# Another order of the stages on all four engines, and register-addressed DMAs for the conditioning of blocks 2 to 7

## The chip, the cores and the metric

One core of a Trainium2 chip runs one program. The engines are TensorE (PE), VectorE (DVE), ScalarE (ACT), GpSimd (POOL) and the DMA queue of SyncE (SP); each runs its own list of instructions in order and waits on semaphores for the others. The metric is the time of one execution in microseconds on the device; less is better.

## The reference, cut to what matters

`x` has 64 sequences of 32 rows and 256 columns: 2048 rows. The float work is done to float32 accuracy.

```python
x = x + attn(cond(x, itok_B_1_198, cond_weights))        # cond: 'bct,bcd->bdt' with weights[state of b], 32 x 32
#   attn(h): xn = layernorm(h) * gamma + beta; z, gate = split(xn @ W_in.T)          # 2 x 512 columns
#            o = z*sigmoid(clip z) * softmax(-dt) * silu(clip gate);  o @ W_out.T + h
x = x + ffn(cond2(x, W, A, Bm, scalings, itok_B_0_6))    # cond2: x@W.T + scaling * (x@A[i].T)@Bm[i].T
#   ffn(y): rows quantised to int8 by their absolute maximum, int matmul, rescaled, + bias
```

## The kernel before, in words

The 2048 rows are cut into 8 blocks of 256 rows (2 tiles of 128 rows, 8 sequences). A block passes these stages, named as in the code: `mix` (the conditioning, a matmul with a block-diagonal 128x128 matrix `wdiag` for each tile, four 32x32 weights on its diagonal), `head_stats`, `inverse_std`, `normalise`, `xn_transpose`, `xn_affine`, `xn_high`, `xn_low` (layer norm, transposed, split into a high and a low part), `w_in_gate` and `w_in_z` for two pairs of 128-column chunks, the clips, sigmoids and products between them (`gate_clip`, `gate_sigmoid`, `gate_silu`, `z_clip`, `z_sigmoid`, `z_silu`, `combine`), `o_high` and `o_low`, `w_out` for each pair, `residual`, then the second half: `x1_transpose`, `x1_high`, `x1_low`, `lora_a`, `project`, `lora_mask`, `lora_b`, `row_scale`, `q_round`, `q_transpose`, `q_copy`, `ffn`, `rescale` and `finish`. Each float matmul is three: high by high, high by low, low by high. So a call of `w_in_gate`, `w_in_z` or `w_out` for one pair of one block is 12 matmuls of 256 columns.

The order is written out by hand. After a prologue for block 0, each engine runs `turn(i)` for i = 1 to 7, a fixed list in which the first half of block i, the second half of blocks i-1 and i-2 and the layer norm of block i+1 are laced, and then a written-out end. PE opens with `keep_warm`, matmuls whose result nobody reads.

The conditioning weights come by `gather` on POOL: one indirect DMA for each of 16 tiles fetches 128 rows of 32 floats by an index for each partition (`widx`, made by DVE), four before block 0 and two in each turn. For block 0 DVE, for later blocks POOL (`diagonal`), multiplies what came with a mask and so fills the block-diagonal matrix. ACT's queue loads the four quarters of W_in and block 1 of x once the first gather has landed; SP waits for the gathers of block 1 (`in_wcond[1]`) before it loads everything else. PE's list has `mix(1)` ahead of the first `w_in_gate(0, 0)`, and `mix(1)` needs the gathers of tiles 2 and 3.

Of the kernel before, what the change touches and what calls it, by code (L numbers as in the profile page):

```python
# [18 lines left out]
PER_TILE = P // CH  # L19
ADAPTERS, RANK = 8, 16  # L20
# [16 lines left out]
def build(nc, t_in, out):  # L37
# [6 lines left out]
    with ctx:  # L44
# [5 lines left out]

        def bank(name):
# [86 lines left out]
        in_wcond = [None] + [sem(f"in_wcond{b}") for b in range(1, BLOCKS)]  # L138
        diag_done = sem("diag_done")
        out_done = sem("out_done")  # L140

        idx_f, idx_done = sem("idx_f"), sem("idx_done")
        consts, warm_set = sem("consts"), sem("warm_set")
        dt_min, dt_exp, dt_inv, dt_w = sem("dt_min"), sem("dt_exp"), sem("dt_inv"), sem("dt_w")
        winhi_done, winlo_first, winlo_done = sem("winhi_done"), sem("winlo_first"), sem("winlo_done")
        wouthi_done, woutlo_done, hi_w, lo_w = (
            sem("wouthi_done"), sem("woutlo_done"), sem("hi_w"), sem("lo_w"))
        mask_f, lmask_done, wq_done = sem("mask_f"), sem("lmask_done"), sem("wq_done")

        diag0_done, h0_ps, st0_done, mv0_done, ve0_done, rstd0_done = (  # L150
# [11 lines left out]
            sem("g_ps"), sem("z_ps"), sem("gclip_done"), sem("gsig_done"), sem("gsilu_done"))  # L162
        zclip_done, zsig_done, zsilu_done = sem("zclip_done"), sem("zsig_done"), sem("zsilu_done")
        o_done, ohi_done, olo_done, o_ps = sem("o_done"), sem("ohi_done"), sem("olo_done"), sem("o_ps")

        x1_done, x1t_ps, x1hi_done, x1lo_done = (
# [47 lines left out]
        def _(sp):  # L214
            def row(name):
                return t_in[name].rearrange("(a d) -> a d", a=1)

            sp.dma_start(cond[:, :], t_in["cond"]).then_inc(in_cond, 16)
# [23 lines left out]
        def _(pe):  # L242
# [13 lines left out]
            def xn_transpose_first(t):  # L256
                pe.wait_ge(xn0_done, t + 1)
                for k in range(KD):
                    last = nc.tensor.transpose((bank_o, bank_z[1])[t][:, 0, k * P:(k + 1) * P],
                                               xn[:, t, k * P:(k + 1) * P], ident[:, :])  # L260
                last.then_inc(xnt0_ps, 1)

            def mix(b):
                pe.wait_ge(in_x[b], 16)
                pe.wait_ge(diag_done, b)
                if b > 1:
                    pe.wait_ge(xnlo_done, b - 1)
# [20 lines left out]
            def w_in_gate(b, p):  # L288
# [4 lines left out]
                if b == 0 and p == 0:  # L293
                    pe.wait_ge(winlo_first, 1)
                elif b == 0:
                    pe.wait_ge(winlo_done, 2 * p)
                w_in(bank_g[p][:, 0, :], b, p, 0, 0)
                w_in(bank_g[p][:, 1, :], b, p, 0, 1).then_inc(g_ps, 1)

            def w_in_z(b, p):  # L300
                if b == 0:
                    pe.wait_ge(winlo_done, 2 * p + 1)
                else:
                    pe.wait_ge(o_done, PAIRS * (b - 1) + p + 1)
                first = w_in(z_part(b, p, 0), b, p, 1, 0)
                if halved(b, p):
                    first.then_inc(z_ps, 1)
                    pe.wait_ge(gclip_done, PAIRS * BLOCKS)
                w_in(z_part(b, p, 1), b, p, 1, 1).then_inc(z_ps, 1)
# [8 lines left out]
            def w_out(b, p):  # L318
                if b == 0:
                    pe.wait_ge(woutlo_done, p + 1)  # L320
                elif p == 0:
                    pe.wait_ge(x1_done, b)
                pe.wait_ge(olo_done, PAIRS * b + p + 1)
                for w in (2 * p, 2 * p + 1):
                    if w % 2 and halved(b, p):
                        pe.wait_ge(olo_done, PAIRS * b + p + 2)
                    for t in range(TILES):
                        last = w_out_part(b, w, t, w == CHUNKS - 1)
                        if w == CHUNKS - 1 and (b == LAST or t == TILES - 1):
                            last.then_inc(o_ps, 1)  # L330

# [9 lines left out]
            def lora_a(b, n=0):  # L341
                u = parts(b)[n]
                if b == 0:
                    pe.wait_ge(lo_w, 2)
# [47 lines left out]
            def keep_warm(count, m):  # L392
                for _ in range(count):
                    mm(bank_g[1][:, 0, 0:P], m, m, start=True, stop=True)

            def turn(i):
                w_in_gate(i, 0)
                if has(i - 2):
                    lora_b(i - 2)
                if i == 1:  # L400
                    w_out(0, 0)
                if has(i + 1):
                    mix(i + 1)
                w_in_z(i, 0)
                w_out(i - 1, 1)
                if has(i - 2):
                    q_transpose(i - 2)
                w_in_gate(i, 1)
                if i == LAST:
                    x1_transpose(i - 1)  # L410
                    ffn(i - 2)
                    w_in_z(i, 1)
                    w_out(i, 0)
                else:
                    w_in_z(i, 1)
                    x1_transpose(i - 1)
                    xn_transpose(i + 1)
                    if has(i - 2):
                        ffn(i - 2)
                    w_out(i, 0)  # L420
                lora_a(i - 1)
                project(i - 1)

            pe.wait_ge(warm_set, 1)
            keep_warm(14, warm[:, :])
            mix_first(0)
            mix_first(1)
            pe.wait_ge(in_ident, 16)
            keep_warm(4, ident[:, :])
            xn_transpose_first(0)  # L430
            keep_warm(4, ident[:, :])
            xn_transpose_first(1)
            mix(1)
            keep_warm(4, ident[:, :])

            w_in_gate(0, 0)
            w_in_z(0, 0)
            xn_transpose(1)
            w_in_gate(0, 1)
            w_in_z(0, 1)  # L440
            for i in range(1, BLOCKS):
                turn(i)
            w_out(LAST, 1)
            x1_transpose(LAST, 0)
            x1_transpose(LAST, 1)
            lora_b(LAST - 1)
            lora_a(LAST, 0)
            project(LAST, 0)
            lora_a(LAST, 1)
            lora_b(LAST, 0)  # L450
            q_transpose(LAST - 1)
            project(LAST, 1)
            lora_b(LAST, 1)
            ffn(LAST - 1)
            q_transpose(LAST, 0)
            ffn(LAST, 0)
            q_transpose(LAST, 1)
            ffn(LAST, 1)

        @block.vector  # L460
        def _(dve):
            def diagonal_first(t):
                dve.wait_ge(in_wcond0[t], 16)
# [47 lines left out]
            def x_plus_h(b):  # L511
                nc.vector.tensor_tensor(xrow[:, b], bank_h[:, :, :], xrow[:, b], ALU.add).then_inc(xh_done, 1)
# [6 lines left out]
            def gate_clip(b, p):  # L519
                dve.wait_ge(g_ps, PAIRS * b + p + 1)  # L520
                nc.vector.tensor_scalar(gclip[:, p], bank_g[p][:, :, :], 15.0, -15.0,  # L521
                                        ALU.min, ALU.max).then_inc(gclip_done, 1)

            def z_clip(b, p):
                dve.wait_ge(z_ps, PAIRS * b + p + 1)
                nc.vector.tensor_scalar(zclip[:, p], bank_z[p][:, :, :], 15.0, -15.0,
                                        ALU.min, ALU.max).then_inc(zclip_done, 1)

            def z_silu(b, p):
                dve.wait_ge(zsig_done, PAIRS * b + p + 1)  # L530
# [5 lines left out]
                last.then_inc(zsilu_done, 1)  # L536

            def combine(b, p):
                n = PAIRS * b + p + 1
                dve.wait_ge(gsilu_done, n)  # L540
                dve.wait_ge(zsilu_done, n)
                nc.vector.tensor_tensor(o[:, p], bank_z[p][:, :, :], gsilu[:, p], ALU.mult).then_inc(o_done, 1)  # L542

            def z_clip_half(c):
                n = PAIRS * BLOCKS + c
                dve.wait_ge(z_ps, n)
                nc.vector.tensor_scalar(zclip[:, 1, c, :], z_part(LAST, 1, c), 15.0, -15.0,
                                        ALU.min, ALU.max).then_inc(zclip_done, 1)

            def z_silu_half(c):  # L550
                n = PAIRS * BLOCKS + c
                w = CHUNKS - 2 + c
                dve.wait_ge(zsig_done, n)
                nc.vector.scalar_tensor_tensor(
                    out=z_part(LAST, 1, c), in0=z_part(LAST, 1, c), scalar=dtw[:, w:w + 1], in1=zsig[:, 1, c, :],
                    op0=ALU.mult, op1=ALU.mult).then_inc(zsilu_done, 1)

            def combine_half(c):
                n = PAIRS * BLOCKS + c
                if c == 0:  # L560
                    dve.wait_ge(gsilu_done, n)
                dve.wait_ge(zsilu_done, n)
                nc.vector.tensor_tensor(o[:, 1, c, :], z_part(LAST, 1, c), gsilu[:, 1, c, :],
                                        ALU.mult).then_inc(o_done, 1)

            def residual(b, n=0):
                u = parts(b)[n]
                dve.wait_ge(o_ps, b + 1 + n)
# [58 lines left out]
            def win_low(p, half):  # L627
                dve.wait_ge(winhi_done, 2 * p + half + 1)
                nc.vector.tensor_tensor(win_lo[:, p, half], win[:, p, half], win_hi[:, p, half].bitcast(F32),  # L629
                                        ALU.subtract).then_inc(winlo_done, 1)  # L630

            def low_weights(n, lo, w, hi):
                dve.wait_ge(hi_w, n)
                nc.vector.tensor_tensor(lo[:, :, :], w[:, :, :], hi[:, :, :].bitcast(F32),
                                        ALU.subtract).then_inc(lo_w, 1)

            def adapter_mask():
# [452 lines left out]
```

## Time and profile before

| | |
|---|---|
| runs | 156.35, 156.65 and 154.31 us; median 156.35 us |
| profiled execution | 156.72 us |
| its span, first to last instruction | 154.9 us |
| around the span | 1.8 us |
| PE, DVE, POOL, ACT busy | 132.9, 107.4, 94.3, 72.8 us |

Busy PE time is that of matmuls as the profile models their ends. The granted clock of PE is given as a share of full speed (1.00 is 2.4 GHz, 0.50 is 1.2 GHz).

### The profile page before, as it was taken

What the parts mean: (1) busy time and instruction counts of PE and PEld (TensorE: products, weight loads), DVE (VectorE), ACT (ScalarE), POOL (GpSimd) and SP (SyncE); (2) the same over time, 40 slices, a digit from 0 to 9 for tenths busy, and PEclk for the clock granted to TensorE, in tenths of its full rate; (3) what the DMA queues carried; (4) which work ended last, traced back from release to release, by engine and by line L of the source; (5) the groups of instructions that cost most, each with busy time, mean ns of one, the idle gap of its engine ahead of it and who ended that gap; (6) DMA issues with size and microseconds to landing.
All of it is one profiled execution on the core that took longest, in us unless ns stands there. A gap on an engine that the chain in (4) does not pass through costs nothing.

```text
span 154.9 us, 2543 instructions
## 1 busy us (share of the span) xinstructions
PE 132.9 (86%) x970; PEld 124.4 (80%) x970; DVE 107.4 (69%) x231; ACT 72.8 (47%) x138; POOL 94.3 (61%) x110
## 2 busy tenths in 40 slices
PE   7848867799579999999899999999999997969840
PEld 7737846788569998999899999989998996968610
DVE  0236757759764878797858886788678887645494
ACT  1416275531571268346815763494177435511530
POOL 2386373598665646885988587958636661581060
PEclk9977995999968999999999999999999999999997
DMA  3236798000000000020020002000200020002004
GB/s 98 58 117 238 240 265 273 4 0 6 4 4 0 8 2 0 14 67 1 0 72 8 0 0 68 12 0 2 72 0 0 0 68 4 0 0 68 0 0 135
DMA packets 7483, 7.41 MB, mean 48 GB/s; under 512 B 1456, under 2 KB 6576, under 8 KB 7472
## 3 DMA queue, kind: packets, MB, share of 16 engines
q1 hardware_dynamic: 5392, 5.35, 10.8%
q10 hardware_dynamic: 1568, 1.65, 3.3%
q0 software_dynamic: 512, 0.26, 1.0%
q8 instruction: 7, 0.11, 0.3%
q14 instruction: 4, 0.03, 0.1%
HBM read 5.16 MB, written 2.10 MB: 47 GB/s over the span
## 4 chain that ended last, share of the span: by engine, by line
DVE 28%; PE 23%; POOL 20%; ACT 15%; DMA 6%; issue 6%; ACTq 0%; DVEq 0%; POOLq 0%
POOL wcond L923 6%; POOL o_lo L963 6%; DVE ps_z L533 4%; POOL gsilu L959 3%; DMA wcond<-in_wcond,widx 3%; DVE o L542 3%; PE ps_y L368 3%; ACT xn L775 3%; DVE yscale L597 3%; DMA cols<-in_cols 3%; DVE ymax L594 2%; PE ps_o L246 2%; POOL rstd L952 2%; ACT o_hi L800 2%; ACT gsig L792 2%
## 5 line engine op out<-in xcount | busy, mean ns | idle before, releaser
L963 POOL TENSOR_TENSOR o_lo<-o,o_hi 128x512 fp32r<-128x512 f32 x15 | 19.4, 1295 | 22.1 <-ACT o_hi L800 22.1
L959 POOL TENSOR_TENSOR gsilu<-gclip,gsig 128x512 f32<-128x512 f32 x16 | 20.6, 1290 | 3.0 <-ACT gsig L792 2.9
L246 PE MATMUL ps_g<-xnt_hi,win_hi 128*128 128x256 f32 x66 | 19.8, 300 | 1.8 <-DVE win_lo L629 1.8
L923 POOL DMA_INDIRECT wcond<-in_wcond,widx x16 | 16.6, 1035 | 7.8 <-DMA cols<-in_cols 4.2
L246 PE MATMUL ps_o<-wout_hi,o_hi 128*128 128x256 f32 x60 | 18.1, 302 | 2.7 <-POOL o_lo L963 2.7
L246 PE MATMUL ps_z<-xnt_hi,win_hi 128*128 128x256 f32 x62 | 19.0, 307 | 0.6 <-DVE win_lo L629 0.6
L792 ACT ACTIVATE gsig<-gclip 128x512 f32<-128x512 f32 x16 | 10.1, 633 | 19.1 <-DVE gclip L521 19.1
L248 PE MATMUL ps_g<-xnt_hi,win_lo 128*128 128x256 f32 x66 | 19.1, 289 | 0.0
L247 PE MATMUL ps_g<-xnt_lo,win_hi 128*128 128x256 f32 x66 | 19.0, 288 | 0.0
L533 DVE SCALAR_TENSOR_TENSOR ps_z<-ps_z,dtw,zsig 128x256 f32<-128x256 f32 x30 | 13.2, 486 | 6.2 <-ACT zsig L796 6.2
L247 PE MATMUL ps_o<-wout_lo,o_hi 128*128 128x256 f32 x60 | 17.4, 291 | 0.0
L248 PE MATMUL ps_z<-xnt_hi,win_lo 128*128 128x256 f32 x62 | 17.4, 281 | 0.0
L248 PE MATMUL ps_o<-wout_hi,o_lo 128*128 128x256 f32 x60 | 17.4, 290 | 0.0
L247 PE MATMUL ps_z<-xnt_lo,win_hi 128*128 128x256 f32 x62 | 17.4, 280 | 0.0
L521 DVE TENSOR_SCALAR gclip<-ps_g 128x512 f32<-128x512 f32 x16 | 10.9, 684 | 8.7 <-PE ps_g L248 8.7
L800 ACT CAST o_hi<-o 128x512 fp32r<-128x512 f32 x15 | 9.3, 620 | 14.4 <-DVE o L542 14.3
L986 POOL TENSOR_TENSOR f<-f,fbias 128x512 f16<-128x512 f32 x7 | 9.1, 1294 | 10.5 <-DVE f L610 10.5
L246 PEld LDWEIGHTS ps_o<-wout_hi,o_hi 128*128 128x128 f32 x60 | 11.8, 196 | 4.3 <-issue 4.2
L246 PEld LDWEIGHTS ps_g<-xnt_hi,win_hi 128*128 128x128 f32 x66 | 13.0, 196 | 2.0 <-DVE win_lo L629 2.0
L247 PEld LDWEIGHTS ps_g<-xnt_lo,win_hi 128*128 128x128 f32 x66 | 13.1, 198 | 0.0
L248 PEld LDWEIGHTS ps_g<-xnt_hi,win_lo 128*128 128x128 f32 x66 | 13.0, 197 | 0.0
L246 PEld LDWEIGHTS ps_z<-xnt_hi,win_hi 128*128 128x128 f32 x62 | 11.7, 189 | 1.3 <-DVE win_lo L629 1.1
(162 smaller groups left out, 386.2 us busy)
## 6 DMA issues: line engine op xcount, KB each, us to landing
xrow<-in_x SPq DMA_DIRECT2D x7, 256.0 KB, 5.5
out<-xrow SPq DMA_DIRECT2D x7, 256.0 KB, 2.1
win<-in_win ACTq DMA_DIRECT2D x4, 256.0 KB, 4.4
wout<-in_wout SPq DMA_DIRECT2D x1, 512.0 KB, 3.9
dtrow<-in_dt ACTq DMA_DIRECT2D x1, 256.0 KB, 3.9
wcond<-in_wcond,widx POOLq DMA_INDIRECT x16, 2.5
xrow<-in_x ACTq DMA_DIRECT2D x1, 256.0 KB, 3.7
wc<-in_wc SPq DMA_DIRECT2D x1, 256.0 KB, 4.5
```

What stands on the lines that cost most here:

```text
L246: mm(dst, stat[0], mov[0], start=start, stop=False, **kw)
L247: mm(dst, stat[0], mov[1], start=False, stop=False, **kw)
L248: return mm(dst, stat[1], mov[0], start=False, stop=stop, **kw)
L368: last = mm(y_bank(b, u)[:, t, :], xam[:, t * P:(t + 1) * P], lb[:, :], start=False, stop=True, skip_group_check=True)
L521: nc.vector.tensor_scalar(gclip[:, p], bank_g[p][:, :, :], 15.0, -15.0, ALU.min, ALU.max).then_inc(gclip_done, 1)
L533: last = nc.vector.scalar_tensor_tensor(out=bank_z[p][:, c, :], in0=bank_z[p][:, c, :], scalar=dtw[:, w:w + 1], in1=zsig[:, p, c, :], op0= ...
L792: nc.scalar.activation(gsig[:, p], gclip[:, p], ACT.Sigmoid).then_inc(gsig_done, 1)
L800: nc.scalar.copy(o_hi[:, p], o[:, p]).then_inc(ohi_done, 1)
L923: nc.gpsimd.indirect_dma_start(wcond[:, t, :], None, t_in["wcond"], bass.IndirectOffsetOnAxis(ap=widx[:, t:t + 1], axis=0))\
L959: nc.gpsimd.tensor_tensor(gsilu[:, p], gclip[:, p], gsig[:, p], ALU.mult).then_inc(gsilu_done, 1)
L963: nc.gpsimd.tensor_tensor(o_lo[:, p], o[:, p], o_hi[:, p].bitcast(F32), ALU.subtract).then_inc(olo_done, 1)
L986: nc.gpsimd.tensor_tensor(f16[:, b % 2], f1[:, b % 2], fbias[:, :].rearrange("p (o d) -> p o d", o=1).broadcast_to([P, TILES, D]), ALU.add ...
```

## The change

Every engine gets a written-out list in place of `turn`; the stages themselves compute what they computed, and PE runs the same 26 `keep_warm` matmuls, 18 of them ahead of `mix_first(0)` and 8 between `mix(1)` and `w_in_gate(0, 0)`. Many semaphores that counted both pairs are split by pair, and waits are added where the new order needs them.

The conditioning matrices of blocks 2 to 7 are no longer gathered. POOL clears them first of all (`clear_diagonals`, one memset of 128x1536 floats), DVE clamps a row of 64 states (`dma_states`), and SP, for each of 48 sequences, loads the state into a register (`value_load`) and issues a DMA of 32x32 floats from the address worked out from it straight onto the diagonal. Blocks 0 and 1 are still gathered; `gathers` no longer waits for `in_cols`, and POOL's `diagonal` is left for block 1 alone. The first loads move from ACT's queue to SP's, the first quarter of W_in ahead of the wait; SP no longer waits for the gathers of block 1. The low part of the first quarter of W_in moves from POOL to DVE.

```diff
             sp.dma_start(xrow[:, 0], x_dram[0]).then_inc(in_x[0], 16)
-            sp.wait_ge(in_wcond[1], 16 * TILES)
+            sp.dma_start(win[:, 0, 0], t_in["win"][:, 0, 0]).then_inc(in_win[0][0], 16)
+            sp.wait_ge(in_wcond0[0], 16)
+            sp.dma_start(xrow[:, 1], x_dram[1]).then_inc(in_x[1], 16)
+            sp.dma_start(win[:, 0, 1], t_in["win"][:, 0, 1]).then_inc(in_win[0][1], 16)
+            sp.dma_start(win[:, 1, 0], t_in["win"][:, 1, 0]).then_inc(in_win[1][0], 16)
+            sp.dma_start(win[:, 1, 1], t_in["win"][:, 1, 1]).then_inc(in_win[1][1], 16)
             sp.dma_start(wout[:, :, :], t_in["wout"]).then_inc(in_wout, 16)
             sp.dma_start(xrow[:, 2], x_dram[2]).then_inc(in_x[2], 16)
+            sp.wait_ge(zeroed, 1)
+            sp.wait_ge(state_done, 1)
+            conditioning(2)
             sp.dma_start(wc[:, :, :], t_in["wc"]).then_inc(in_wc, 16)
             sp.dma_start(la[:, :, :], t_in["la"]).then_inc(in_la, 16)
...
             sp.dma_start(xrow[:, 3], x_dram[3]).then_inc(in_x[3], 16)
+            conditioning(3)
             sp.dma_start(wq8[:, :, :], t_in["wq"]).then_inc(in_wq, 16)
...
             for b in range(4, BLOCKS):
                 sp.dma_start(xrow[:, b], x_dram[b]).then_inc(in_x[b], 16)
+                conditioning(b)
+            def conditioning(b):
+                for n in range(b * TILES * PER_TILE, (b + 1) * TILES * PER_TILE):
+                    of = sp.value_load(state[0:1, n:n + 1], min_val=0, max_val=STATES - 1)
+                    t, j = n // PER_TILE, n % PER_TILE
+                    part = slice(j * CH, (j + 1) * CH)
+                    sp.dma_start(wdiag[part, t, part], wcond_dram[of]).then_inc(in_wdiag[b], 16)
```

PE's new list, cut to the opening, one turn of the middle and the end, several calls on a line (before: the functions above):

```diff
+            warm_up(); keep_warm(4); mix_first(0); mix_first(1); xn_transpose_first(0); xn_transpose_first(1)
+            mix(1); keep_warm(4); keep_warm(4)
+            w_in_gate(0, 0); w_in_gate(0, 1); xn_transpose(1); w_in_z(0, 0); w_in_z(0, 1); mix(2)
+            w_in_gate(1, 0); w_in_z(1, 0); w_in_gate(1, 1); w_out(0, 0); w_out(0, 1); w_in_z(1, 1)
+            x1_transpose(0); xn_transpose(2); w_out(1, 0); lora_a(0); project(0); lora_b(0); mix(3)
...
+            w_in_gate(4, 0); lora_b(2); mix(5); w_in_z(4, 0); w_in_z(4, 1); q_transpose(2); w_out(3, 1)
+            w_in_gate(4, 1); x1_transpose(3); ffn(2); xn_transpose(5); w_out(4, 0); lora_a(3); project(3)
...
+            w_out(6, 0); lora_a(5); project(5); lora_b(5); w_in_gate(7, 0); w_in_z(7, 0); w_in_gate(7, 1)
+            w_out(6, 1); w_in_z(7, 1); q_transpose(5); x1_transpose(6); ffn(5); w_out(7, 0); w_out(7, 1)
+            lora_a(6); project(6); x1_transpose(7, 0); x1_transpose(7, 1); lora_b(6); lora_a(7, 0); lora_a(7, 1)
+            project(7, 0); lora_b(7, 0); q_transpose(6); project(7, 1); lora_b(7, 1); ffn(6)
+            q_transpose(7, 0); q_transpose(7, 1); ffn(7, 0); ffn(7, 1)
```

DVE's new list in its opening and in block 1 (`ffn_weights` waits for `in_wq`, the load behind `conditioning(3)` on SP):

```diff
+            normalise_first(1); x_plus_h_first(1); win_low(0, 0); affine_second(); xn_low_first(0)
+            head_stats(1); xn_low_first(1); win_low(1, 0); x_plus_h(1); gate_clip(0, 0); win_low(0, 1)
+            win_low(1, 1); x_plus_h_first(0); gate_clip(0, 1); z_clip(0, 0); xn_low(1); z_clip(0, 1)
...
+            residual(0); z_clip(1, 1); ffn_weights(); x1_low(0); wc_low(); adapter_mask(); lora_mask(0)
```

ACT and POOL have lists of the same kind. On ACT `la_high` and `wc_high` stand between the stages of block 0; on POOL the indirect DMAs and all `diagonal`s but one are gone.

## Rows read from the trace of the kernel before

**Rows 1.** The page: busy time by engine; the chain of waits by engine.

```profile
PE 132.9 (86%) x970; PEld 124.4 (80%) x970; DVE 107.4 (69%) x231; ACT 72.8 (47%) x138; POOL 94.3 (61%) x110
...
DVE 28%; PE 23%; POOL 20%; ACT 15%; DMA 6%; issue 6%; ACTq 0%; DVEq 0%; POOLq 0%
```

**Rows 2.** Windows, whole span by stage: us, busy us (instructions), PE clock, DMA share, GB/s.

```profile
17.77:44.05 26.28, 19.76 (x139) 17.79 (x138) 19.75 (x36) 13.01 (x26) 19.12 (x23) 0.94 0.33 104
44.05:122.65 78.60, 77.40 (x601) 74.80 (x601) 60.98 (x128) 42.19 (x78) 54.73 (x63) 0.98 0.06 16
93.14:107.80 14.66, 14.42 (x117) 13.93 (x115) 11.68 (x26) 8.32 (x16) 11.79 (x14) 1.00 0.07 21
...
122.65:150.00 27.35, 23.00 (x172) 20.10 (x170) 17.57 (x41) 11.07 (x22) 10.92 (x11) 1.00 0.06 20
150.00:154.90 4.90, 0.00 (x0) 0.00 (x0) 2.69 (x5) 0.00 (x0) 1.20 (x1) 0.83 0.32 107
```

**Rows 3.** Timeline of the opening: start us, us, engine, line, out<-in, count [idle].

```profile
1.04 5.98 PE L394 MATMUL ps_g<-warm 128*128 128x128 f32 x28 [1.04 <-DVE warm L683]
...
6.10 1.18 POOL L923 DMA_INDIRECT wcond<-in_wcond,widx  x1 [4.21 <-DMA cols<-in_cols]
...
8.71 0.34 ACTq L883 DMA_DIRECT2D win<-in_win  x1
...
10.08 1.02 POOL L923 DMA_INDIRECT wcond<-in_wcond,widx  x1 [0.30 <-issue]
...
15.25 0.62 POOL L929 TENSOR_TENSOR wdiag<-wcond,cols 128x256 f32<-128x256 f32 x1 [0.81 <-DMA wcond<-in_wcond,widx]
...
16.02 1.10 PE L269 MATMUL ps_h<-xrow,wdiag 128*128 128x256 f32 x4 [1.30 <-POOL wdiag L929]
...
16.96 1.05 PE L394 MATMUL ps_g<-ident 128*128 128x128 f32 x8
...
17.16 0.76 DVE L504 BATCH_NORM_STATS2 stats<-ps_h 128x6 f32<-128x256 f32 x2 [0.73 <-PE ps_h L269]
...
17.77 0.37 PE L246 MATMUL ps_g<-xnt_hi,win_hi 128*128 128x256 f32 x1
```

**Rows 4.** Waits of PE, 17.7 to 44.1: us, times, longest.

```profile
PE ps_o L246 <- POOL o_lo L963: 2.1, 3, 1.1
PE ps_g L246 <- DVE win_lo L629: 1.8, 1, 1.8
```

**Rows 5.** Windows of the two slow-clock stretches and of what precedes them.

```profile
23.79:27.37 3.58, 2.93 (x13) 2.64 (x13) 2.84 (x5) 1.63 (x4) 1.72 (x2) 0.55 0.76 259
44.05:47.50 3.45, 3.45 (x16) 3.45 (x17) 2.52 (x6) 1.60 (x4) 1.09 (x1) 0.51 0.02 5
...
20.18:23.79 3.61, 1.58 (x12) 1.14 (x11) 2.11 (x3) 3.46 (x8) 2.34 (x3) 0.97 0.89 237
40.20:44.05 3.85, 1.09 (x9) 0.89 (x9) 3.17 (x6) 3.02 (x7) 2.65 (x5) 1.00 0.00 0
```

**Rows 6.** DMA queues, packets: 12 to 13 us; then the gathers', 14 to 15.2 us.

```profile
q10 hardware_dynamic: 185, 0.32, 92.5%
q0 software_dynamic: 22, 0.01, 3.8%
...
q0 software_dynamic: 20, 0.01, 2.5%
```

**Rows 7.** SP's issues: line L232 (ns min/median/max); W_q's, us to landing.

```profile
L232 SPq DMA_DIRECT2D xrow<-in_x x4: 434/470/2115, 19.9 to 21.4; - x4
...
wq<-in_wq SPq DMA_DIRECT2D x1, 64.0 KB, 3.9
```

**Rows 8.** Timeline of the end: a step of DVE, PE's last matmuls.

```profile
149.23 0.96 DVE L621 TENSOR_TENSOR f<-f,fbias 128x256 f16<-128x256 f32 x1
...
149.60 0.39 PE L388 MATMUL ps_z<-wqb,qt 128*128 128x256 bf16 x2 [0.57 <-ACT qt L827]
```

More of the change, by code:

```diff
@@ L390, in ffn, with keep_warm @@
                 last.then_inc(f_ps, 1)
-            def keep_warm(count, m):
+            def keep_warm(count):
                 for _ in range(count):
[L394 to L422, printed above, removed]
@@ L446, in _ @@
[L446 to L458, printed above, removed]
+            mix(2)
+            w_in_gate(1, 0)
+            w_in_z(1, 0)
+            w_in_gate(1, 1)
+            w_out(0, 0)
@@ new lines, in _ @@
+            w_out(0, 1)
+            w_in_z(1, 1)
+            x1_transpose(0)
+            xn_transpose(2)
+            w_out(1, 0)
+            lora_a(0)
+            project(0)
+            lora_b(0)
+            mix(3)
+            w_in_gate(2, 0)
+            w_in_z(2, 0)
+            w_in_gate(2, 1)
+            w_out(1, 1)
+            q_transpose(0)
+            w_in_z(2, 1)
+            xn_transpose(3)
+            x1_transpose(1)
+            ffn(0)
+            w_out(2, 0)
+            lora_a(1)
@@ new lines, in _ @@
+            project(1)
+            w_in_gate(3, 0)
+            lora_b(1)
+            mix(4)
+            w_in_z(3, 0)
+            w_in_z(3, 1)
+            q_transpose(1)
+            w_out(2, 1)
+            w_in_gate(3, 1)
+            x1_transpose(2)
+            ffn(1)
+            xn_transpose(4)
+            w_out(3, 0)
+            lora_a(2)
+            project(2)
+            w_in_gate(4, 0)
+            lora_b(2)
+            mix(5)
+            w_in_z(4, 0)
+            w_in_z(4, 1)
@@ new lines, in _ @@
+            q_transpose(2)
+            w_out(3, 1)
+            w_in_gate(4, 1)
+            x1_transpose(3)
+            ffn(2)
+            xn_transpose(5)
+            w_out(4, 0)
+            lora_a(3)
+            project(3)
+            w_in_gate(5, 0)
+            lora_b(3)
+            mix(6)
+            w_in_z(5, 0)
+            w_in_z(5, 1)
+            q_transpose(3)
+            w_out(4, 1)
+            w_in_gate(5, 1)
+            x1_transpose(4)
+            ffn(3)
+            xn_transpose(6)
@@ new lines, in _ @@
+            w_out(5, 0)
+            lora_a(4)
+            project(4)
+            w_in_gate(6, 0)
+            lora_b(4)
+            mix(7)
+            w_in_z(6, 0)
+            w_in_z(6, 1)
+            q_transpose(4)
+            w_out(5, 1)
+            w_in_gate(6, 1)
+            x1_transpose(5)
+            ffn(4)
+            xn_transpose(7)
+            w_out(6, 0)
+            lora_a(5)
+            project(5)
+            lora_b(5)
+            w_in_gate(7, 0)
+            w_in_z(7, 0)
@@ new lines, in _ @@
+            w_in_gate(7, 1)
+            w_out(6, 1)
+            w_in_z(7, 1)
+            q_transpose(5)
+            x1_transpose(6)
+            ffn(5)
+            w_out(7, 0)
+            w_out(7, 1)
+            lora_a(6)
+            project(6)
+            x1_transpose(7, 0)
+            x1_transpose(7, 1)
+            lora_b(6)
+            lora_a(7, 0)
+            lora_a(7, 1)
+            project(7, 0)
+            lora_b(7, 0)
+            q_transpose(6)
+            project(7, 1)
@@ L742, in _ @@
-            row_scale(b, 0)
-            row_scale(b, 1)
-            rescale(b - 1)
-            rescale(b, 0)
+            gate_clip(1, 0)
+            z_clip(1, 0)
+            head_stats(2)
+            z_silu(1, 0)
+            gate_clip(1, 1)
+            combine(1, 0)
+            x_plus_h(2)
+            residual(0)
+            z_clip(1, 1)
+            ffn_weights()
+            x1_low(0)
+            wc_low()
+            adapter_mask()
+            lora_mask(0)
+            xn_low(2)
@@ new lines, in _ @@
+            x_plus_h(4)
+            z_clip(3, 0)
+            head_stats(4)
+            z_silu(3, 0)
+            combine(3, 0)
+            residual(2)
+            z_clip(3, 1)
+            gate_clip(3, 1)
+            z_silu(3, 1)
+            x1_low(2)
+            rescale(1)
+            xn_low(4)
+            lora_mask(2)
+            gate_clip(4, 0)
+            combine(3, 1)
+            row_scale(2)
+            x_plus_h(5)
+            z_clip(4, 0)
+            head_stats(5)
+            z_silu(4, 0)
@@ new lines, in _ @@
+            z_silu(5, 1)
+            x1_low(4)
+            rescale(3)
+            xn_low(6)
+            lora_mask(4)
+            gate_clip(6, 0)
+            combine(5, 1)
+            row_scale(4)
+            x_plus_h(7)
+            z_clip(6, 0)
+            head_stats(7)
+            z_silu(6, 0)
+            combine(6, 0)
+            residual(5)
+            z_clip(6, 1)
+            gate_clip(6, 1)
+            z_silu(6, 1)
+            x1_low(5)
+            rescale(4)
+            lora_mask(5)
@@ L889, in _ @@
+            loads()
+            decay()
             win_high(0, 0)
```

707 lines of the change are left out of this document (426 added, 281 removed).

## The prediction, made before the run

> **What bounds the kernel now.** The first two rows of the page contradict each other: the chain that ended last is spread over DVE, PE and POOL, as of a kernel held by latency, yet PE is busy 132.9 of 154.9 us [rows 1]. The windows by stage settle it, so read those before the chain [rows 2]. From 44.05 to 122.65 us PE is idle for 78.60 - 77.40 = 1.2 us: there it is the bound. A whole block with its clock at 1.00 takes 14.66 us, 14.42 of it busy, while DVE, POOL and ACT are busy 11.68, 11.79 and 8.32 us. A new order gains next to nothing there. What it can win lies outside: before the first `w_in_gate(0, 0)` (17.77 us, [rows 3]), between it and 44.05 (26.28 - 19.76 = 6.5 us idle), after `project(5)` ends at 122.65 (27.35 - 23.00 = 4.35 us idle, and 4.9 us with no PE at all). The waits of PE before 44.05 name `o_low` (2.1 us, three times) and the low parts of W_in (1.8 us) [rows 4]. Third, the clock: in two stretches it is granted about 0.5 [rows 5], that is 1.2 GHz for 2.4, with PE busy 2.93 and 3.45 us. That work would have taken half: 3.2 us lost. What went before was a thinly used PE (1.58 busy of 3.61 us, 1.09 of 3.85).
>
> I keep one frame: PE's work between the start G of `w_in_gate(0, 0)` and the end of `project(5)` holds the same calls in both orders. Before it takes 122.65 - 17.77 = 104.9 us, of which 6.5 + 1.2 = 7.7 us idle and 3.2 us the slow clock; 94.0 us are work. So the change is the sum of four terms: where G goes, how much idle time is left, how much slow clock, and the end.
>
> **Term 1, the opening: G from 17.77 to 20.3 us, +2.5.** `gathers` loses its wait for `cols` and starts some 0.6 us earlier (6.10 before, [rows 3]). The new memset stands ahead of it. Its cost is bounded by nothing below and, above, by six times the 128x256 product (0.62 us), 3.7 us; POOL idles 4.21 us there [rows 3], so nothing. DVE's two small steps on the states: from nothing to half a us, taken at nothing. The loads that ACT issued at 8.71 go out on SP at 8.1, with W_out and block 2 of x now right behind them: 1.8 MB where 1.3 MB ran (a quarter of W_in or a block of x is 0.26 MB). In the trace the last two gathers run beside the loads, 22 of their packets against 185 in one us, and the last 20 come after 14 us [rows 6]; the product on them starts at 15.25. With the earlier start and the longer load beside it I leave that where it is: `mix(1)` at 15.9 (14.5 to 17.5). After it come 8 `keep_warm`, where 4 stood, and G cannot come before them. A `keep_warm` takes 5.98 / 14 = 0.43 us at the program's start and (17.77 - 16.96) / 4 = 0.20 at full clock [rows 3]. So G = 15.9 + 0.95 + 1.6 = 18.5 at full clock, 15.9 + 1.7 + 3.4 = 21.0 at half. Between `mix_first(1)` and `mix(1)`, some 5 us, PE's new list has only four transposes, the ident `keep_warm`s that filled that stretch being gone. That is thinner than what preceded the falls of the clock [rows 5], so I take 20.3. DVE's new order, which puts `head_stats(1)` (0.76 us, [rows 3]) ahead of `xn_low_first(1)`, adds a wait for `mix(1)` to G, and the `keep_warm`s hide it; at full clock it would be level with them.
>
> **Term 2, idle time from G to `project(5)`: 7.7 to 1.7 us, -6.0.** I laid PE's new list end to end from G = 20.3 with 1.42 us for each call of 12 matmuls, and the other engines' lists against it. `w_in_gate(0, 1)` now fills the time in which the low part of the first z quarter is made, and block 1's gate and z come ahead of `w_out(0, 0)`, so that `o_low` is ready about 1 us before PE gets there. What is left: 0.1 to 0.2 us ahead of `w_in_z(0, 0)`, 0.5 to 0.7 ahead of `mix(2)` (which waits for `xn_low(1)`, behind two `win_low`s on DVE). In the middle each wait of PE has been met 0.1 to 2 us before; the tightest are `project(i-1)` on `rescale(i-2)` and `x1_transpose` on `residual`. I add 0.9 us for small misses there: 1.7. The 12 indirect DMAs taken off POOL (1.02 + 0.30 us each, [rows 3], 2.6 us a block) give nothing themselves, since PE is the bound; they pull `o_low` forward.
>
> **The register DMAs, at nothing while SP keeps ahead.** No row shows a register load, nor a DMA issued from a register's address. For load and issue together the nearest rows are SP's own issue, 0.47 us with a longest of 2.1 [rows 7], and an indirect DMA on POOL, 1.32. I take 0.95 (two issues' worth), between 0.47 and 2.1. Behind them on SP: after the first six loads (10.9 us) come `conditioning(2)`, five loads, `conditioning(3)`, and then W_q. It lands at 10.9 + 5 x 0.47 + 3.9 [rows 7] + 16 c = 17.15 + 16 c: 32.4 us at c = 0.95. DVE wants it at `ffn_weights`, by my walk at 37.5 us, and `x1_low(0)`, for which PE would wait, has 0.5 us to spare. So they are hidden up to c = 1.3. `mix(2)`, 27.2 in the walk, and `la_high` come later than their data at that c. By the Trainium skill ("DMA: Bandwidth & Descriptors", "Latency and other measured facts") a `tensor_load` costs at least some 600 ns; with the issue above that makes an estimate of c = 1.07 and W_q at 34.3 us, still in time. No run so far shows it.
>
> **Term 3, slow clock: 3.2 to 0.7 us, -2.5.** After G no gap of the walk comes near the thin stretches of [rows 5]. I keep 0.7 for a clock that recovers late.
>
> **Term 4, the end: -3.5.** From `project(5)` on, the new list has no step that waits for `rescale(5)` in front of `project(6)`, and `x1_transpose(6)` finds `residual(6)` done. My walk has the last `ffn` end 23.05 us after `project(5)`; with 0.85 for misses 23.9, where it was 27.35. The 4.9 us after it stay: `rescale`, `finish_last` (each step slowed beside POOL's last `finish`, as the 0.96 us step is, [rows 8]), the output DMA.
>
> Sum: 2.5 - 6.0 - 2.5 - 3.5 = -9.5. The profiled execution took 156.72 us, so 147.2; against the median of 156.35, 147.
>
> **The rivals.**
>
> A. The register DMAs become the bound of the opening. W_q lands late, `ffn_weights` stands in DVE's list with `x1_low(0)`, `xn_low(2)` and `z_silu(1, 1)` behind it, and PE stops at `lora_a(0)`. Each 0.1 us of c over 1.3 costs 1.6 us. At c = 1.5 that is 3 us, 150; from c = 1.9 nothing is gained, and at 2.1, SP's longest issue [rows 7], 17.15 + 33.6 - 38 = 12.7 us are lost: 160, slower than before. For it: 48 small transfers on one queue, each behind a load that must return first. Against it: SP's issues overlap their landing (0.47 us against 3.9), and of the four in that row the median is the short one. The Trainium skill says the same against the change in its own terms ("DMA: Bandwidth & Descriptors", "Rules for kernel authors"): gather many small transfers into a large one, for under 64 KB one pays mostly overhead. If that overhead were paid one after another, it would be this case; the rows of SP's issues speak against that. Chance 0.07 for the full case, 0.13 for a part of it (149 to 155).
>
> B. The gathers of block 1 starve longer behind 1.8 MB than behind 1.3: at 0.32 MB a us [rows 6] 1.6 us more or somewhat over, and `mix(1)` at 18. G becomes 22 to 23: 149 to 150. For it: their last packets came when the loads thinned out [rows 6]. Against it: others went through at full load. Chance 0.10.
>
> C. The fixed order stalls in the middle, where the walk has PE waits met by tenths: 0.5 us in each of 7 blocks and a spell of slow clock make 4 to 5 us: 151 to 152. For it: DVE's slack in a block is 14.66 - 11.68 = 3 us and its steps stretch beside POOL's [rows 8]. Against it: POOL is relieved by 2.6 us a block. Chance 0.15, a fifth of it worse than 153.2.
>
> D. The change does not do what it seems to: PE stays the bound, and what is won between G and 44 comes back as stalls before the end, where nothing but the end's 3.5 us is left: 153. Chance 0.05.
>
> **How the numbers follow.** My forecast (143.5 to 149) has 0.50, A 0.20, B 0.10, C 0.15, D 0.05. Low end: G at 18.5 and all misses spared, 147 - 1.8 - 0.9 - 0.85 = 143.5. High end: 153, which takes in B, most of C and half of A's part, and leaves out some 0.12 above and 0.05 below. A measurement of this kernel can hardly tell 2% (153.2 to 159.5) from no change. Faster by over 2%: the forecast, B, four fifths of C and half of A's part, rounded, 0.82; slower by over 2%: most of A's full case, 0.06; the rest, 0.12.
>
> **What would show it.** G near 20 with the clock below 1 just before it; PE's idle time from G to `project(5)` under 3 us; `w_out(0, 0)` with no wait; no wait of DVE for W_q; SP's register DMAs at most 1.3 us apart; last `ffn` about 24 us after `project(5)`. Wrong at once: a gap on DVE ahead of `ffn_weights`, `mix(2)` waiting for a DMA, or slow-clock windows in the middle.

## The result, and the profile after

The changed kernel takes 142.18 us (median of 4 runs, 141.86 to 142.95) against 156.49 (154.31 to 156.65) beside it: 0.916 of the time before, 95% interval 0.904 to 0.928. That is faster, as forecast, but by 14.3 us where 9.5 were summed up, and below the low end of the range (143.5). The profiled execution took 142.95 us with a span of 141.1, against 154.9.

The page of the kernel after: busy time by engine, the clock granted to TensorE in 40 slices, the chain that ended last.

```profile
PE 127.0 (90%) x970; PEld 121.2 (86%) x970; DVE 101.6 (72%) x234; ACT 72.6 (51%) x138; POOL 78.5 (56%) x92
...
PEclk9995559999999999999999999999999999999995
...
PE 80%; DMA 7%; DVE 5%; POOL 4%; issue 2%; ACT 1%; DVEq 0%; ACTq 0%; POOLq 0%
```

Against [rows 1] the chain has changed its nature: 80% of it is PE, where DVE, PE and POOL shared it. PE does the same 970 instructions in 127.0 us busy instead of 132.9. The slow clock that the prediction counted (3.2 us) is a part of these 5.9 us; for the rest it has no place.

Windows of the kernel after, in the frame of the prediction (from the first `w_in` to the end of `project(5)`, one block of it, from there to the last `ffn`, the rest): us, then busy us (instructions) of PE, PEld, DVE, ACT and POOL, clock, DMA share, GB/s.

```profile
21.29:112.63 91.34, 91.29 (x738) 89.74 (x738) 73.51 (x157) 54.32 (x101) 54.47 (x62) 1.00 0.13 37
70.11:84.29 14.18, 14.18 (x117) 13.93 (x115) 11.12 (x24) 8.02 (x15) 8.36 (x10) 1.00 0.12 38
112.63:136.13 23.50, 22.28 (x172) 20.04 (x170) 16.25 (x39) 10.72 (x22) 12.70 (x12) 1.00 0.07 23
136.13:141.10 4.97, 0.00 (x1) 0.00 (x0) 2.68 (x5) 0.00 (x0) 1.24 (x2) 0.62 0.32 106
```

The first row is the answer to the first two of [rows 2]: PE has no idle time left and the clock is 1.00, and the stretch takes 91.3 us. The prediction said that it holds 94.0 us of work. A block takes 14.18 us, not 14.66.

Timeline of the opening of the kernel after, for [rows 3]:

```profile
9.07 0.94 POOL L1193 DMA_INDIRECT wcond<-in_wcond,widx  x1 [0.30 <-issue]
...
15.49 0.62 POOL L1200 TENSOR_TENSOR wdiag<-wcond,cols 128x256 f32<-128x256 f32 x1 [3.80 <-DMA wcond<-in_wcond,widx]
...
16.25 2.05 PE L302 MATMUL ps_h<-xrow,wdiag 128*128 128x256 f32 x4 [3.25 <-POOL wdiag L1200]
...
18.09 3.44 PE L431 MATMUL ps_g<-warm 128*128 128x128 f32 x16
...
21.29 0.37 PE L275 MATMUL ps_g<-xnt_hi,win_hi 128*128 128x256 f32 x1
```

The last gather is issued at 9.07 us and its product starts at 15.49; `mix(1)` follows at 16.25 (15.9 forecast), at half clock (2.05 us instead of 1.10), the eight `keep_warm` as well (0.43 us each), and G is 21.29.

Timeline of SP after, for [rows 7] (the register DMAs of block 2, and W_q), and DVE's `ffn_weights`, a cast with no wait in front of it:

```profile
11.40 7.96 SPq L234 DMA_DIRECT2D wdiag<-in_wcond  x8
...
30.92 0.42 SPq L256 DMA_DIRECT2D wq<-in_wq  x1
```

```profile
38.05 0.42 DVE L763 CAST wqb<-wq 128x512 bf16<-128x512 int8 x1
```

Eight pairs of load and issue take (7.96 - 0.32) / 7 = 1.09 us each, 0.32 being one issue (the median of the 48); the six blocks lie between 1.08 and 1.18. No engine waits for one of them.

### The profile page after: what moved, and what is told of

Its sections match the earlier page's. It is cut to its first block, busy times and chain, and to the rows that moved or that the text cites. A ratio compares the mean times of both kernels' runs of the same rounds, so it can differ in the third digit from the quotient of the medians.

```text
span 141.1 us, 2836 instructions
## 1 busy us (share of the span) xinstructions
PE 127.0 (90%) x970; PEld 121.2 (86%) x970; DVE 101.6 (72%) x234; ACT 72.6 (51%) x138; POOL 78.5 (56%) x92
## 3 DMA queue, kind: packets, MB, share of 16 engines
q1 hardware_dynamic: 8544, 6.86, 15.9%
## 4 chain that ended last, share of the span: by engine, by line
PE 80%; DMA 7%; DVE 5%; POOL 4%; issue 2%; ACT 1%; DVEq 0%; ACTq 0%; POOLq 0%
PE ps_g L275 6%; PE ps_g L276 6%; PE ps_g L277 6%; PE ps_z L275 5%; PE ps_z L277 5%; PE ps_z L276 5%; PE ps_h L302 5%; PE ps_o L275 5%; PE ps_o L276 5%; PE ps_o L277 5%; DMA wcond<-in_wcond,widx 4%; PE ps_y L405 4%; DMA cond<-in_cond 3%; PE ps_y L275 2%; PE ps_y L276 2%; PE ps_y L277 2%
## 5 line engine op out<-in xcount | busy, mean ns | idle before, releaser
L275 PE MATMUL ps_g<-xnt_hi,win_hi 128*128 128x256 f32 x66 | 19.2, 290 | 0.0
L627 DVE TENSOR_SCALAR gclip<-ps_g 128x512 f32<-128x512 f32 x16 | 11.0, 685 | 10.6 <-PE ps_g L277 10.1
L276 PE MATMUL ps_g<-xnt_lo,win_hi 128*128 128x256 f32 x66 | 18.5, 280 | 0.0
L277 PE MATMUL ps_g<-xnt_hi,win_lo 128*128 128x256 f32 x66 | 18.5, 280 | 0.0
L275 PE MATMUL ps_z<-xnt_hi,win_hi 128*128 128x256 f32 x62 | 18.4, 297 | 0.0
L277 PE MATMUL ps_o<-wout_hi,o_lo 128*128 128x256 f32 x60 | 16.9, 282 | 0.0
L276 PE MATMUL ps_o<-wout_lo,o_hi 128*128 128x256 f32 x60 | 16.9, 281 | 0.0
L632 DVE TENSOR_SCALAR zclip<-ps_z 128x512 f32<-128x512 f32 x15 | 10.3, 687 | 3.1 <-PE ps_z L277 3.0
L275 PEld LDWEIGHTS ps_g<-xnt_hi,win_hi 128*128 128x128 f32 x66 | 12.5, 189 | 0.1
L276 PEld LDWEIGHTS ps_g<-xnt_lo,win_hi 128*128 128x128 f32 x66 | 12.4, 188 | 0.1
L276 PEld LDWEIGHTS ps_z<-xnt_lo,win_hi 128*128 128x128 f32 x62 | 11.7, 189 | 0.1
```

Of the source, the lines that this page charges most:

```text
L275: mm(dst, stat[0], mov[0], start=start, stop=False, **kw)
L276: mm(dst, stat[0], mov[1], start=False, stop=False, **kw)
L277: return mm(dst, stat[1], mov[0], start=False, stop=stop, **kw)
```

## The experiments

All compute the reference in full. Each was timed in turns with the kernel before, and the ratio with its interval is to that. The kernel before had medians of 154.34 to 155.99 us beside them and 156.49 beside the changed kernel, so a difference from the changed kernel is surest where the ratios show it as well.

**The two parts apart.** First the order without the register DMAs: the lists of the four engines as after, but POOL gathers blocks 2 to 7, with gathers and diagonals at the places in its turns where they stood before.

```diff
-            conditioning(b)            # SP, blocks 2 to 7
+            inverse_std(i + 1); diagonal(i + 2); ...; o_low(i, 1)    # POOL, turn i
+            gather(TILES * (i + 3)); gather(TILES * (i + 3) + 1)
```

> The order of after on all four engines, but blocks 2 to 7 are gathered and spread on POOL as before, and no register DMA is issued. If the order alone makes TensorE the bound (my theory), POOL carries its six pairs of gathers and six diagonals in the shade of TensorE, as it has room for them: 78.5 us of 141.1 are busy in the changed kernel. Expected 142 to 144 us, with no idle of TensorE in the middle. If it is POOL's relief that gives the gain (the rival), the gathers come back into the path: 148 us or more, with waits on what POOL makes (o_lo, gsilu, rstd).

Measured: 152.28 us, 0.985 (0.976 to 0.994). My theory falls. Two windows of this kernel (the frame, and one block) and a piece of its chain of waits (start us, us, what):

```profile
20.32:122.22 101.90, 95.26 (x740) 91.08 (x739) 73.45 (x158) 54.42 (x101) 70.83 (x82) 0.98 0.06 18
70.68:86.64 15.96, 14.85 (x115) 13.92 (x115) 10.94 (x25) 8.01 (x16) 13.66 (x16) 1.00 0.12 36
```

```profile
80.15 1.30 POOL o_lo L1227
...
81.60 1.04 POOL wcond L1187
...
82.94 0.94 POOL wcond L1187
...
83.91 1.31 POOL gsilu L1223
...
85.30 0.69 DVE o L647
85.99 0.61 DVE xrow L676
...
86.64 0.66 PE ps_a L368 x4
```

POOL is busy 13.66 of 15.96 us in this block (it holds two `finish`es; the next, with one, is 11.48 of 15.86), and two gathers (2.3 us) stand in its queue between an `o_lo` and the `gsilu` on which DVE's next product, the `residual` behind it and PE's `x1_transpose` hang. So in the new order POOL's queue is a link of the chain, and a block takes longer than before (14.66). That is about half of the 10.6 us by which the frame is longer than in the changed kernel. Most of the rest comes from one wait in the opening, at POOL's queue as well: `mix(2)` for its diagonal, behind two gathers, after which PE runs 3.26 us at 0.50 of the clock (29.84 to 33.10).

```profile
PE ps_h L298 <- POOL wdiag L1193: 3.1, 1, 3.1
```

Second, the register DMAs without the order:

```diff
             sp.dma_start(xrow[:, 2], x_dram[2])
+            conditioning(2)                # and 3 to 7, as after
-            gather(TILES * (i + 3)); gather(TILES * (i + 3) + 1); diagonal(i + 2)   # POOL
```

> The order of before on every engine, but blocks 2 to 7 conditioned by register DMAs, so that POOL is relieved. My theory: little, 152 to 156 us, because the stalls of the middle come from the order; only the waits on o_lo of the first two blocks may shrink. The rival (POOL's relief gives the gain): 149 us or less.

Measured: 155.29 us, 1.004 (0.998 to 1.010): nothing. The parts are worth -2.3 and +0.6 us alone by those ratios and -13 together.

**Is it the register DMAs, or the place of the gathers?** The same POOL gathers and diagonals, moved to where POOL idles in the trace of after (2.93 us ahead of the second `gsilu` of block 4; the diff is against the kernel with the order alone, one block of it):

```diff
             o_low(3, 1)
-            gather(12); gather(13)
             gate_silu(4, 0)
             inverse_std(5)
-            diagonal(6)
             o_low(4, 0)
+            gather(12); gather(13)
             gate_silu(4, 1)
+            diagonal(6)
             finish(2)
             o_low(4, 1)
```

> The order of after with the gathers and diagonals of blocks 2 to 7 on POOL, but set where POOL is idle in the changed kernel (2.3 us for a pair of gathers, behind the first o_lo of a block or its second gsilu, 0.6 us for the diagonals behind the next gsilu), not at the places of before. If only their place cost the 10 us of the run with the order alone, this comes near the changed kernel: 142 to 145 us. If POOL's time itself is what the order has no room for (the rival, the register DMAs are then a needed part of the change), 148 us or more.

Measured: 146.31 us, 0.950 (0.945 to 0.955), between the two. One wait of PE, behind two gathers in the opening, is what is left of it (waits of PE: us, times, longest; window behind the wait; chain of waits):

```profile
PE ps_a L368 <- DVE xrow L676: 3.0, 2, 2.5
...
39.67:44.00 4.33, 4.33 (x36) 4.25 (x37) 3.69 (x8) 3.42 (x7) 1.81 (x2) 1.00 0.02 4
```

```profile
32.14 1.29 POOL o_lo L1227
...
33.60 1.04 POOL wcond L1187
...
34.95 0.96 POOL wcond L1187
...
35.93 1.30 POOL gsilu L1223
```

So I moved these two as well, into POOL's free time ahead of its first `gsilu`:

```diff
             inverse_std(1)
             diagonal(2)
+            gather(6); gather(7)
             gate_silu(0, 0)
...
             gate_silu(0, 1)
+            diagonal(3)
             o_low(0, 0)
             o_low(0, 1)
-            gather(6); gather(7)
             gate_silu(1, 0)
             inverse_std(2)
-            diagonal(3)
```

> As the run with the gathers in POOL's gaps, but the two gathers of block 3 go into the one gap that is left in the opening (2.4 us ahead of the first gsilu, 21.7 to 24.1 us), and its diagonal behind the second gsilu, so that no gather stands between the o_lo of block 0 and the gsilu of block 1, where the run before lost 2.5 us and some clock. If register DMAs are worth only the places of these few instructions in POOL's queue: 142 to 143.5 us, as the changed kernel without one of them. If POOL's 17 us of gathers and diagonals cost something wherever they stand (the rival): 145 us or more again.

Measured: 142.91 us, 0.918 (0.909 to 0.927): the changed kernel's time (0.916) with not one register DMA. What they buy is that no place in POOL's queue has to be found.

**How near SP was to being late** (rival A). Each register load is made twice:

```diff
+                    sp.value_load(state[0:1, n:n + 1], min_val=0, max_val=STATES - 1)
                     of = sp.value_load(state[0:1, n:n + 1], min_val=0, max_val=STATES - 1)
```

> The changed kernel, with each register load on SP made twice (the first is not used), so that a sequence costs SP about 1.7 to 1.8 us in place of 1.13. The prediction's rival A then holds: W_q is issued at about 41 us and lands at about 44 us, behind the 38 us at which DVE asks for it, and the six blocks need 14 us of SP each, about the pitch of a block. Expected 146 to 150 us, with DVE waiting for W_q and mixes waiting for register DMAs. If SP had more room than I read from the trace (the rival), 142 to 143 us.

Measured: 148.57 us, 0.962 (0.956 to 0.969). Timeline of SP, the longest wait of DVE (36 to 44 us), and windows of this kernel:

```profile
11.64 12.14 SPq L235 DMA_DIRECT2D wdiag<-in_wcond  x8
...
39.92 0.42 SPq L257 DMA_DIRECT2D wq<-in_wq  x1
```

```profile
DVE wqb L764 <- DMA wq<-in_wq: 3.0, 1, 3.0
```

```profile
40.37:43.44 3.07, 0.00 (x0) 0.03 (x1) 1.62 (x3) 1.18 (x3) 1.26 (x1) 0.87 0.36 103
43.44:47.50 4.06, 4.06 (x19) 4.06 (x20) 3.08 (x8) 0.00 (x0) 0.00 (x0) 0.50 0.23 75
47.50:50.00 2.50, 2.50 (x10) 2.03 (x9) 0.94 (x2) 0.62 (x1) 1.27 (x1) 0.61 0.01 2
```

A pair now takes (12.14 - 0.32) / 7 = 1.69 us, and DVE waits 3.0 us for W_q, so the data would have been just in time at 1.69 - 3.0 / 16 = 1.50 (1.3 forecast). The stall is paid nearly twice: PE stops for 3.07 us, and then runs 6.56 us at 0.50 and 0.61 of the clock, which is 4.06 x 0.5 + 2.5 x 0.39 = 3.0 us lost. The mixes that I expected to wait for register DMAs did not.

**What a stall costs beyond its idle time.** PE waits 24 times within the frame, and once behind it, for the end of its own last matmul:

```diff
                 w_in(bank_g[p][:, 1, :], b, p, 0, 1).then_inc(g_ps[p], 1)
+                if 2 <= b <= 6:
+                    pe.wait_ge(g_ps[p], b + 1)
```

(the same behind `w_in_z` and `w_out(b, 1)`).

> The changed kernel, but TensorE waits 25 times (five times a block, blocks 2 to 6) for the end of its own last matmul before it goes on: each time its pipe runs empty, and no other engine is asked for more. My theory is that such a stall costs more than the idle time that the profile shows: 0.2 to 0.3 us each, 5 to 7.5 us in all (147 to 150 us), with far less idle shown on TensorE. The rival: a stall costs just the idle that is shown, so the rise is the added idle, and the busy time of TensorE stays at 127 us.

Measured: 149.24 us, 0.966 (0.957 to 0.976). The frame, and the first row that the waits view has for PEld (for PE it has none in the frame):

```profile
19.33:117.95 98.62, 97.14 (x740) 90.66 (x739) 73.49 (x158) 55.22 (x101) 55.39 (x64) 1.00 0.13 36
```

```profile
PEld ps_g L275 <- PE ps_o L277: 1.1, 4, 0.3
```

The frame grows by 98.62 - 91.34 = 7.28 us, 0.30 a wait, of which 97.14 - 91.29 = 5.85 us, 0.24 a wait, appear as busy time of PE, and 0.06 as idle time. In a stream the matmuls follow one another in less than they last in the profile (0.12 us against 0.28), so one that nothing follows shows its whole length as work. Timeline of PE, two matmuls of `w_in_z` and what comes behind a wait:

```profile
61.48 0.28 PE L276 MATMUL ps_z<-xnt_lo,win_hi 128*128 128x256 f32 x1
61.60 0.28 PE L277 MATMUL ps_z<-xnt_hi,win_lo 128*128 128x256 f32 x1
61.94 0.66 PE L420 MATMUL ps_y<-ident,qf 128*128 128x128 f32 x4
```

The start behind the wait comes 0.34 us after the last one in place of 0.12, and the first matmul behind it delays the next by some 0.06 to 0.11 more. The Trainium skill has a price for a part of that ("TensorE: Matmul & The Clock Gate", "Single matmul latency"): besides its columns a lone warm bf16 matmul takes some 166 ns. The 0.28 - 0.12 = 0.16 us of the last matmul agree with it, but an estimate from it alone, 24 x 0.166 = 4.0 us, is short of the 7.28 that the run shows.

**The end by itself.** After, with the lists of before from `project(5)` on, on all four engines:

```diff
             w_out(7, 0)
-            w_out(7, 1)
             lora_a(6)
             project(6)
+            w_out(7, 1)
             x1_transpose(7, 0)
```

(and the rest of the end likewise).

> The changed kernel, but from the last projection of block 5 on all four engines work in the order of before. If the end is worth what the two traces show (28.5 us against 32.3 from there to the end), this costs 3.8 us: 146 us. If the end is bound by TensorE's work in either order (the rival), 142 to 143 us.

Measured: 145.70 us, 0.942 (0.934 to 0.949), 3.5 us more than after. The longest of PE's waits in its end is the one that the prediction named, `project(6)` behind `rescale(5)`:

```profile
PE ps_y L275 <- DVE f L721: 1.3, 1, 1.3
```

**The opening.** Three kernels. One holds the clock with more dummy matmuls:

```diff
-            keep_warm(4)  mix_first(0) mix_first(1) xn_transpose_first(0) xn_transpose_first(1)
-            mix(1) keep_warm(4) keep_warm(4)
+            keep_warm(9)  mix_first(0) keep_warm(1) mix_first(1) keep_warm(6) xn_transpose_first(0)
+            xn_transpose_first(1) keep_warm(12) mix(1) keep_warm(5)
```

> The changed kernel, with more dummy matmuls of TensorE in its opening (9, 1, 6, 12 and 5 in the gaps between the stages, in place of 4 ahead and 8 behind), so that the clock doesn't fall to half between 11 and 21 us. The first mix of block 1 should take 1.05 us in place of 2.05 and the first matmul of w_in should start at about 18.7 us in place of 21.3. If TensorE is the bound from there to the end (my theory), the whole kernel gains that: 139 to 140 us. If what follows waits for something other than TensorE (the rival), 141 to 142 us.

Measured: 140.61 us, 0.913 (0.910 to 0.916). Its timeline:

```profile
15.82 1.10 PE L302 MATMUL ps_h<-xrow,wdiag 128*128 128x256 f32 x4 [0.48 <-POOL wdiag L1202]
...
18.37 0.39 PE L275 MATMUL ps_g<-xnt_hi,win_hi 128*128 128x256 f32 x1 [0.33 <-DVE xnt_lo L600]
```

G comes 2.9 us earlier and the span is 2.9 us shorter (138.2). The medians differ by 1.6 only: G of the unchanged opening is 19.33, 20.72 and 21.29 us in the three profiles that have it (the kernel with the drains, the one with the end of before, and after). By the ratios, 0.913 against 0.916 (0.904 to 0.928), the two kernels are not told apart, so the gain of this one rests on the profiled runs and the medians.

The next keeps dummy matmuls ahead of the first stages (9, 1, 6 and 6) and puts the first gate of block 0 ahead of `mix(1)`, with steps of DVE and ACT moved to match:

```diff
-            mix(1) keep_warm(4) keep_warm(4) w_in_gate(0, 0) w_in_gate(0, 1)
+            w_in_gate(0, 0) mix(1) w_in_gate(0, 1)      # DVE: xn_low_first(1) ahead of head_stats(1)
```

> As the kernel with the clock held, but the gate matmuls of block 0 go ahead of the mix of block 1, so that TensorE no longer waits for the four gathers: they start at about 14.6 us, and the second gate ends at about 21.1 us in place of 26.8. With TensorE as the bound behind it: 137 to 138.5 us. The rival is that a stall in block 0 or 1 takes it back (the transposes of block 1 then wait for its normalised rows): 140 us or more.

Measured: 141.41 us, 0.916 (0.912 to 0.920), a miss: the rival holds. G is 14.32, but `xn_transpose(1)` then waits for the normalised rows, and the clock falls again behind the wait (0.56 from 21.51 to 25.00 us):

```profile
21.51 0.77 PE L309 MATMUL ps_h<-ident,xn 128*128 128x128 f32 x4 [2.67 <-ACT xn L985]
```

The last goes at what both wait for, the gathers of block 1, by keeping the loads away from them. It also holds the clock with dummy matmuls and moves steps of DVE and ACT; of its edit only SP's list is shown:

```diff
             sp.dma_start(xrow[:, 1], x_dram[1])
-            sp.dma_start(win[:, 0, 1] ...)
             sp.dma_start(win[:, 1, 0] ...)
+            conditioning(2, 0, 3)
+            sp.dma_start(win[:, 0, 1] ...)
             sp.dma_start(win[:, 1, 1] ...)
-            sp.dma_start(wout ...)
             sp.dma_start(xrow[:, 2], x_dram[2])
+            sp.dma_start(wout ...)
-            conditioning(2)
+            conditioning(2, 3)
```

> The changed kernel with the clock held and an opening in another order: SP sends only x of block 1 and one quarter of W_in after the first gather, then three of block 2's register DMAs, and only then the other quarters, x of block 2 and W_out, so that the gathers of block 1 land without those loads beside them, at about 12 us in place of 15.4. The mix of block 1 then stands right behind the transposes (13 us in place of 16.3), the first w_in at about 14.8 us in place of 21.3, and with a short wait of the transposes of block 1 the mix of block 2 at about 22.7 us, some 5 us ahead of the changed kernel. With TensorE the bound behind it: 137 to 138.5 us. The rival (the gathers take 6 us whatever lies beside them, or the later W_out makes a new wait): 140 us or more.

Measured: 137.76 us, 0.888 (0.879 to 0.897): the best of all, 4.4 us under the changed kernel. Its timeline:

```profile
8.81 0.95 POOL L1195 DMA_INDIRECT wcond<-in_wcond,widx  x1 [0.30 <-issue]
...
11.59 0.62 POOL L1202 TENSOR_TENSOR wdiag<-wcond,cols 128x256 f32<-128x256 f32 x1
...
12.45 1.03 PE L303 MATMUL ps_h<-xrow,wdiag 128*128 128x256 f32 x4
...
22.05 1.10 PE L303 MATMUL ps_h<-xrow,wdiag 128*128 128x256 f32 x4 [0.31 <-DVE xnt_lo L624]
```

The fourth gather is there 2.8 us after its issue, without a wait, where it took 6.3 us beside the loads. The gathers of after and of this kernel, and `mix(2)` of after:

```profile
DMA to landing us min/median/max: 2.3/3.1/6.3
...
DMA to landing us min/median/max: 2.4/2.6/3.6
...
27.70 1.10 PE L302 MATMUL ps_h<-xrow,wdiag 128*128 128x256 f32 x4
```

`mix(2)` is at 22.05 here and at 27.70 in after: 5.65 us, and the spans differ by 141.1 - 135.5 = 5.6. All that the opening wins arrives at the end. How the gain divides between the loads, the clock and the moved steps was not run.

## Why the prediction was wrong

In its own frame, profiled run against profiled run:

| term | forecast | measured |
|---|---|---|
| 1, G | +2.5 | 21.29 - 17.77 = +3.5 |
| 2 and 3, idle time and slow clock from G to `project(5)` | -8.5 | 0.05 - 10.9 = -10.85 |
| "94.0 us are work" | 0 | 91.29 - 94.0 = -2.7 |
| 4, the end | -3.5 | 28.47 - 32.25 = -3.8 |
| sum | -9.5 | -13.85 |

**The step that failed is the frame's "94.0 us are work".** It took the busy time of PE, less what the slow clock cost, for work that no order can remove. The same calls take 91.3 us once PE never waits. The 2.7 us were the unseen part of PE's stalls. With 91.3 in the place of 94.0 the same sum gives 144.5 for the profiled run and a low end of 140.8, and the measured 142.18 lies above that end. The waits of PE in the frame before show 11 stalls:

```profile
PE ps_o L246 <- POOL o_lo L963: 2.7, 5, 1.1
PE ps_a L337 <- DVE xrow L569: 2.2, 3, 1.7
PE ps_g L246 <- DVE win_lo L629: 1.8, 1, 1.8
PE ps_z L246 <- DVE win_lo L629: 0.6, 1, 0.6
PE ps_h L276 <- ACT xn L775: 0.3, 1, 0.3
```

At the 0.24 us of hidden cost that the drained kernel shows for one, they make 2.6 us. A block before holds one of them: 0.24 us of idle time and 0.24 hidden, just the 14.66 - 14.18. The start times in the trace of before say the same. One of the 11:

```profile
58.39 0.28 PE L248 MATMUL ps_z<-xnt_hi,win_lo 128*128 128x256 f32 x1
58.92 0.66 PE L337 MATMUL ps_a<-ident,xrow 128*128 128x128 f32 x4 [0.26 <-DVE xrow L569]
```

The last matmul ahead of each wait and the first behind it take together more than their places in a stream: 0.22 to 0.24 us at the eight stalls with a full clock, 2.8 us at all 11, of which some 0.3 lie in the slow stretches and so in the 3.2 us already. The row of `ps_a` above, `x1_transpose` behind `residual`, is missing among the waits that the prediction lists, though its idle time is in the 7.7 us. And a new order does gain something in the middle: the one stall of a block is worth 0.48 us there. The other part is **the misses kept in terms 2 and 3** (1.7 us of idle time, 0.7 of slow clock), which did not come: the lists had been laid out so that nothing waits. A late G did not hide them: in the clock-held kernel G is 2.9 us earlier, and PE waits for nothing between it and `project(5)` either. 2.7 and 2.35 us make 5.05, and term 4 adds 0.3; term 1 took 1.0 of it back.

**Term 1** had the right mechanism. In the profiled run the clock was at half through all of `mix(1)` and the `keep_warm`s, as in the 21.0 bound, not through part of it; two other profiles with the same opening have G at 19.33 and 20.72, so 20.3 lies within what the runs spread. The clock-held kernel shows the other bound, 18.4 (18.5 by the sum).

**Term 4** was right in cause and near in size: undone by itself it costs 3.5 us, and `rescale(5)` in front of `project(6)` is back.

**The register DMAs at nothing** held: nobody waited for one. Their price was taken at 0.95 us and is 1.09. The Trainium skill's floor for a `tensor_load` ("DMA: Bandwidth & Descriptors", "Latency and other measured facts"), from which the prediction estimated 1.07, agrees: a second load adds (12.14 - 7.96) / 7 = 0.60 us. Rival A was real, at 1.50 instead of 1.3, and dearer past its point than 1.6 us for each 0.1, since a slow clock follows the stall: 0.19 over it cost 6.4 us (0.5 of it a later G). The Trainium skill's warning of many small transfers ("DMA: Bandwidth & Descriptors", "Rules for kernel authors") holds for the single transfer and not for the kernel: 4 KB landed in 1.5 us where 256 KB of x took 3.0 (medians of the page of after), so most of it is overhead, but the 48 overlapped other work, with no one waiting.

**"Give nothing themselves, since PE is the bound; they pull `o_low` forward"** was half right. In the old order they give nothing. In the new one PE is the bound only because they, or better places for the gathers, are out of POOL's queue: the order by itself, with the gathers where they stood, is worth 2 us. So the sum over parts had no term for what one part does to the other; the forecast was spared by the two coming together. Rival C named DVE's slack; the engine to look at was POOL. Of the chances, those listed for a gain of over 2% add up to 0.785, not to the 0.82 that is given.

## What to carry to other kernels

Where an engine is the bound, count its waits and price each above the idle time shown: busy time that is modelled from pipelined instructions contains the pipe's refill, so a stretch without waits is the only measure of the work. Before an off-path engine is called free, look at what stands in its queue between two links of the chain; six pairs of gathers, 2.3 us each, with their products cost 9 us more in one set of places than in another, where they cost next to nothing. When a compute-bound stream waits only in its opening, what is taken off there reaches the end, as long as no new wait takes it back, as one did in the kernel with the early gate. Look there for a small transfer that something waits for, and send the loads beside it a few microseconds later.

## What the runs showed of the hardware

- A wait that empties PE's pipe costs 0.30 us, 0.24 of it booked as busy time (mean of 24).
- A 3.07 us stop of PE was followed by 6.56 us at 0.50 and 0.61 of the clock, 3.0 us more. Stops of 3.1 us (the order alone) and 2.67 us (the early gate) were followed by a slow clock too, one of 2.52 us (the gathers in the gap) was not: 1.00 from its end on.
- A gather of 128 rows issued on POOL landed 6.3 us after its issue beside 1.8 MB of loads and within 2.8 us beside 0.5 MB.
- A register load with its DMA issue takes 1.09 us of SP; a second load adds 0.60.
